# Half of the second batch's first mixture placed beside the first batch's opening

### What does this kernel compute?

```python
x = L0_attn_encoding                                  # (4, 1024, 128)
xn = _layernorm(x)
x = x + attn0(xn) + mixture0(xn)                      # the first layer: both read the same xn
xn = _layernorm(x)
x = x + attn1(xn) + ffn1(xn)                          # the second layer
# attn0:    scores = (xn @ R) @ xn.T, causal softmax, @ xn         (one head of 128)
# mixture0: 16 experts of 64 and a shared one, sigmoid scores, top 2 of 16, times 2.5
# attn1:    16 heads of 8, softmax over all keys
# ffn1:     16 causal heads of 4 with rope on rmsnorm(xn), then a mixture of 8 experts of 256, top 2
```

### Which lines change?

The second batch's tokens are loaded right behind the weights. Its front and the first nine chunks of its first mixture (one half of the tokens) are woven beside the first batch's mixture and opening, behind the first batch's own 18 chunks; the second batch keeps the other nine. The attention tiles and the mixture now add into the batch's own token buffer in place, three buffers in turn, so either may come first, and the statistics of the second norm are a step of their own (`summed`). The second batch's turned tokens lie in `tT` until GpSimd copies them to `xT0`. The wait for the weights is split in two, and GpSimd clears the key stacks after the first norm. Cut to its core:

```diff
     def in_ring(self, what, *how):
-        self.ring.append(PAIRS[len(self.ring) % 2])
+        early = what in ("front_turn", "front_logits") and how == (1,)
+        self.ring.append(PAIRS[1] if early else PAIRS[len(self.ring) % 2])
...
-                        if G % PER == 2 and b + 1 < B:
+                        if G % PER == 2 and 0 < b < B - 1:
                             self.add("x_in", b + 1)
...
+    def second_front(w):
+
+        do = lambda engine, took, item, *after: w.op(engine, item, took, *after)
+        stage = lambda name: ("front", 1, name)
+        at = chain(w, "front", 1, "DVE", (("stats0", 0.9), ("stats1", 0.9), ("moments", 1.3)))
+        at = do("ACT", 2.9, stage("moments"), at)
+        at = chain(w, "front", 1, "DVE", (("normal0", 1.3), ("normal1", 1.1)), at)
+        turned = do("DVE", 1.2, ("front_turn", 1), do("PE", 1.0, ("front_turn", 1), at))
+        at = do("DVE", 0.3, ("front_logits", 1), do("PE", 3.6, ("front_logits", 1), turned))
+        at = do("ACT", 1.6, ("front_logits", 1), at)
+        routed = chain(w, "front", 1, "DVE", (("route0", 2.1), ("route1", 1.0), ("route2", 0.9), ("route3", 1.2), ("route4", 1.6)), at)
+        return turned, routed, at
+
...
-    def mixture(w, b, which, xT, routed, halves, freed=(), mixed=None):
+    def mixture(w, b, which, xT, routed, halves, freed=(), mixed=None, part=(0, 1)):
 
         gates, ups, taken, scaled, hids, downs = [], [], [], [], [], []
-        steps, out = 2 * CHUNKS[which], []
-        for n in range(steps + 1):
+        begin, steps, out = part[0] * CHUNKS[which], (part[-1] + 1) * CHUNKS[which], []
+        for n in range(begin, steps + 1):
             if n < steps:
...
-    def opening(w, b, mixed, project, tiled):
+    def opening(w, b, half_mixed, mixed, project, tiled, routed_next=None):
 
         def do(engine, stage, took, *after):
             return w.op(engine, ("before", b, stage), took, *after)
+        if b == 0:
+            mixed = w.op("DVE", ("weights",), 0.1, mixed)
+            w.op("PE", ("weights",), 0.0, mixed)
+        first_sum = w.op("DVE", ("summed", b, 0), 0.9, half_mixed, tiled[T // 2 - 1])
+        mixed = w.op("DVE", ("summed", b, 1), 0.9, mixed, tiled[-1], first_sum)
         root = do("ACT", "moments", 2.3, do("DVE", "moments", 1.5, mixed))
         n0 = do("DVE", "normal0", 2.0, root)
         n1 = do("DVE", "normal1", 1.1, n0)
         var = do("ACT", "var_c", 0.3, n0)
-        xT = do("ACT", "turn", 1.3, do("PE", "turn", 1.0, n1, project))
-        q = do("DVE", "q", 1.3, do("PE", "q", 2.0, xT, tiled))
+        xT = do("ACT", "turn", 1.3, do("PE", "turn", 1.0, n1, project, routed_next))
+        q = do("DVE", "q", 1.3, do("PE", "q", 2.0, xT, tiled[-1]))
...
-    plan.add("weights")
+    plan.add("x_in", 1)
+    plan.add("experts")
     for b in range(B):
         w = Weave()
         xT = routed = project = joined = None
         if b:
             xT, routed, project, joined = closing(w, b - 1)
         tiled = tiles(w, b)
-        mixed, freed = mixture(w, b, 0, None, None, (tiled[T // 2 - 1], tiled[-1]))
+        if b == 1:
+            mixed, freed = mixture(w, b, 0, None, None, (None, None), part=(1,))
+        else:
+            mixed, freed = mixture(w, b, 0, None, None, (None, None))
         if b:
             mixture(w, b - 1, 1, xT, routed, (joined, joined), freed, mixed[-1])
-        opening(w, b, mixed[-1], project, tiled[-1])
+            opening(w, b, mixed[0], mixed[-1], project, tiled)
+        else:
+            xT1, routed1, scored = second_front(w)
+            more, freed = mixture(w, 1, 0, xT1, routed1, (None, None), freed, mixed[-1], part=(0,))
+            moved = w.op("POOL", ("move_x",), 2.5, xT1, mixed[-1], tiled[-1])
+            opening(w, b, mixed[0], mixed[-1], project, tiled, scored)
         w.run(plan)
         first = PER * b
-        plan.windows(b, front(b + 1) if b + 1 < B else (), w.free, w.when("max_rows", first), [w.when("stack_in", first + n) for n in range(RING)],
+        plan.windows(b, front(b + 1) if 0 < b < B - 1 else (), w.free, w.when("max_rows", first), [w.when("stack_in", first + n) for n in range(RING)],
                      [w.when("piece", first, len(PIECES[0]) - n) for n in (2, 1)])
     w = Weave()
     xT, routed, project, joined = closing(w, B - 1)
...
-        xx = sb("xx", S)
+        x_of = [sb(f"x{n}", S) for n in range(3)]
         xT0 = sb("xT0", S)
-        x1 = [sb(f"x1_{n}", S) for n in range(2)]
         xn = sb("xn", S)
...
+        def normal_of(b):
+
+            return x_of[2] if b == 1 else xn0
+
+        def turned_of(b, half=1):
+
+            return tT if (b, half) == (1, 0) else xT0
 
...
             def x_in(b):
-                if b:
-                    sp.wait_ge(s["y_used"], plan.half0[b - 1, 0] + 2)
-                sp.dma_start(view_t(xx[:]), x_view[b]).then_inc(x_loaded, 16)
+                if b >= 3:
+                    sp.wait_ge(s["y_used"], plan.half0[b - 3, 1] + 2)
+                if b == 2:
+                    sp.wait_ge(s["o0_used"], 2 * T)
+                sp.dma_start(view_t(x_of[b % 3][:]), x_view[b]).then_inc(x_loaded[b % 2], 16)
 
...
+            pool.wait_ge(s["x_norm_ready"], 2)
             for n in range(RING):
                 pool.memset(k_stack[n][:], 0.0).then_inc(s["q_cleared"], 1)
...
+                if what == "move_x":
+                    pool.wait_ge(s["ring_used"], MOVED)
+                    pool.wait_ge(s["gate_psum"], 2 * C0)
+                    pool.wait_ge(s["o0_used"], T)
+                    pool.tensor_copy(xT0[:], tT[:]).then_inc(s["x_moved"], 1)
+                elif what == "maxima":
...
+            added, attended = [0] * B, [0] * B
+
             def mixed(b, which, half):
-                tok = slice(half * HALF, (half + 1) * HALF)
+                tok, x = slice(half * HALF, (half + 1) * HALF), x_of[b % 3]
                 st.wait()
                 dve.wait_ge(s["down_done"], plan.step0[b, which] + (half + 1) * CHUNKS[which])
                 if which == 0:
-                    dve.wait_ge(s["o0_used"], b * T + (half + 1) * T // 2)
-                    dve.tensor_tensor(x1[b % 2][:, tok], xx[:, tok], bank(Y_BANK), ALU.add).then_inc(s["y_used"], 1)
-                    dve.wait_ge(s["y_used"], plan.half0[b, 0] + half + 1)
-                    half_statistics(norms[1], x1[b % 2], half)
+                    dve.wait_ge(x_loaded[b % 2], 16 * (b // 2) + 16)
+                    if attended[b]:
+                        dve.wait_ge(s["o0_used"], b * T + attended[b])
+                    added[b] += 1
+                    dve.tensor_tensor(x[:, tok], x[:, tok], bank(Y_BANK), ALU.add).then_inc(s["y_used"], 1)
                 else:
-                    dve.tensor_tensor(res[:, tok], x1[b % 2][:, tok], bank(Y_BANK), ALU.add).then_inc(s["y_used"], 1)
+                    dve.tensor_tensor(res[:, tok], x[:, tok], bank(Y_BANK), ALU.add).then_inc(s["y_used"], 1)
                     dve.wait_ge(s["y_used"], plan.half0[b, 1] + half + 1)
                     dve.sem_inc(s["out_ready"], 1)
+
+            def summed(b, half):
+
+                dve.wait_ge(s["o0_used"], b * T + (half + 1) * T // 2)
+                dve.wait_ge(s["y_used"], plan.half0[b, 0] + half + 1)
+                half_statistics(norms[1], x_of[b % 3], half)
 
...
```

More of the change, by code:

```diff
@@ L148, in gate @@
             self.step0[b, which], self.spread0[b, which], self.half0[b, which] = self.steps, self.spreads, self.halves
-            self.units_then[b, which], self.ring_then[b, which], self.evacuated_then[b, which] = self.units, len(self.ring), self.evacuated
             self.halves += 2
+        if n % CHUNKS[which] == 0:
+            at = b, which, n // CHUNKS[which]
+            self.units_then[at], self.ring_then[at], self.evacuated_then[at] = self.units, len(self.ring), self.evacuated
         self.steps += 1
@@ L370, in do @@
                     return w.op(engine, (what, b, which, n), took, *after)
-                at = do("PE", "gate", 0.88, last(taken), last(scaled), last(ups), xT if n == 0 else None, *(freed if n == 0 else ()))
+                at = do("PE", "gate", 0.88, last(taken), last(scaled), last(ups), xT if n == begin else None, *(freed if n == begin else ()))
                 gates.append(do("ACT", "gate", 0.6, at, last(scaled, 2), last(gates)))
-                ups.append(do("PE", "up", 0.0 if which == 0 and n % C0 == C0 - 1 else 1.9 if n == 0 else 0.88, at, last(scaled), routed if n == 0 else None, mixed if n == 0 else None))
+                ups.append(do("PE", "up", 0.0 if which == 0 and n % C0 == C0 - 1 else 1.9 if n == 0 else 0.88, at, last(scaled), routed if n == 0 else None, mixed if n == begin else None))
                 scaled.append(do("DVE", "up", 0.7 if which else 1.4, gates[-1], ups[-1], last(scaled), last(hids, 2)))
@@ L383, in mixture @@
                 hids.append(do("DVE", "spread", 0.7, scaled[-1], at, last(downs), last(hids)))
-            if n:
```

(93 more changed lines are left out.)

1 line of the change is left out of this document (added).

### What did one profiled run look like?

How to read it: one execution, slowest core, us unless ns; L and a number is a source line. 1 busy time by engine, 2 the same in 40 slices (tenths; PEclk the granted TensorE clock), 3 DMA queues, 4 the chain that set the end, 5 groups by cost and what they waited for, 6 DMA issues and landing times.

```text
span 2190.3 us, 33681 instructions
## 1 busy us (share of the span) xinstructions
PE 2070.0 (95%) x12072; PEld 962.2 (44%) x12072; DVE 1559.5 (71%) x2854; ACT 1218.0 (56%) x2329; POOL 130.8 (6%) x251
## 2 busy tenths in 40 slices
PE   5968999999999999998999999999999999999889
PEld 3622333435665233343666423343566533334355
DVE  5668887746779887673778888774677987867154
ACT  1323777774431677776342467777443166777621
POOL 2000011100000000110000000110000000111000
PEclk9956999999999999999999999999999998999989
DMA  4060100100042101000013210010004210000000
GB/s 156 1 173 1 30 16 26 31 2 1 1 116 64 35 5 36 16 17 1 1 58 82 44 30 16 26 31 2 1 1 116 61 25 14 21 26 17 1 0 10
DMA packets 46983, 71.75 MB, mean 33 GB/s; under 512 B 7968, under 2 KB 17120, under 8 KB 46432
## 3 DMA queue, kind: packets, MB, share of 16 engines
q1 hardware_dynamic: 46816, 69.61, 12.2%
HBM read 46.25 MB, written 22.54 MB: 31 GB/s over the span
## 4 chain that ended last, share of the span: by engine, by line
PE 87%; DVE 6%; ACT 3%; issue 2%; DMA 1%; SPq 0%; POOL 0%; DVEq 0%; ACTq 0%
PE ps L1550 18%; PE ps L1525 16%; PE ps L1494 16%; PE ps L1416 8%; PE ps L1393 8%; PE ps L1426 7%; DVE row_max L1045 3%; PE ps L1560 2%; PE ps L1345 2%; PE ps L1333 1%; ACT prob L1239 1%; PE ps L1314 1%; PE ps L1527 1%; PE ps L1339 1%; PE ps L1444 1%
## 5 line engine op out<-in xcount | busy, mean ns | idle before, releaser
L1239 ACT ACTIVATE prob<-ps 128x512 f32<-128x512 f32 (+3 forms) x1792 | 867.4, 555 | 350.5 <-PE ps L1525 261.1
L1045 DVE TENSOR_REDUCE row_max<-ps 128x1 f32<-128x1024 f32 x512 | 604.7, 1219 | 94.1 <-PE ps L1494 93.4
L1525 PE MATMUL ps<-q_stack,k_stack 96*128 96x512 bf16 (+4 forms) x1792 | 553.3, 363 | 22.8 <-ACT prob L1239 17.0
L1494 PE MATMUL ps<-k_stack,q_stack 96*128 96x512 bf16 (+4 forms) x1792 | 534.1, 373 | 17.9 <-DVE row_max L1045 8.9
L1042 DVE CUSTOM_DVE_ANT_0 tmp<-ps,const_b 128x128 f32<-128x128 f32 (+7 forms) x512 | 371.4, 756 | 131.6 <-PE ps L1494 118.2
L1550 PE MATMUL ps<-prob,v_ones 128*32 128x512 f32 (+3 forms) x3584 | 438.1, 561 | 2.5 <-ACT prob L1239 2.5
L1525 PEld LDWEIGHTS ps<-q_stack,k_stack 96*128 96x128 bf16 (+1 forms) x1792 | 172.3, 98 | 359.5 <-ACT prob L1239 230.5
L1494 PEld LDWEIGHTS ps<-k_stack,q_stack 96*128 96x128 bf16 (+1 forms) x1792 | 152.1, 99 | 362.3 <-DVE row_max L1042 94.0
L1182 ACT ACTIVATE prob<-ps 128x512 f32<-128x512 f32 x128 | 76.4, 597 | 295.6 <-PE ps L1416 295.5
L1393 PEld LDWEIGHTS ps<-wd,prob 128*128 128x128 f32 (+1 forms) x1600 | 207.1, 191 | 59.4 <-issue 39.1
L1393 PE MATMUL ps<-wd,prob 128*128 128x128 f32 (+1 forms) x1600 | 212.9, 276 | 4.1 <-DVE prob L950 4.1
(11 more groups left out here) (178 smaller groups left out, 1555.0 us busy)
## 6 DMA issues: line engine op xcount, KB each, us to landing
k_stack<-scratch_k SPq DMA_DIRECT2D x48, 256.0 KB, 6.5
q_stack<-scratch_q SPq DMA_DIRECT2D x48, 256.0 KB, 7.1
scratch_k<-tmp SPq DMA_DIRECT2D x36, 256.0 KB, 2.6
k_stack<-scratch_k SPq DMA_DIRECT2D x96, 64.0 KB, 2.2
q_stack<-scratch_q SPq DMA_DIRECT2D x96, 64.0 KB, 2.2
scratch_k<-tmp SPq DMA_DIRECT2D x36, 128.0 KB, 2.4
scratch_q<-tmp SPq DMA_DIRECT2D x12, 256.0 KB, 2.4
xx<-in_x SPq DMA_DIRECT2D x4, 512.0 KB, 4.1
```

The source lines that it names most:

```text
L1045: dve.tensor_reduce(nm[G % 2][:, t, j:j + 1], ring_pair(r)[:], AX_X, ALU.max).then_inc(s["ring_used"], 1)
L1239: act.activation(p_slot(v, j)[:, lo - at:hi - at], bank(UNIT_BANKS[u % 3])[:, 0:hi - lo], ACT.Exp, scale=SCALES[kind_of(G)]).then_inc(s["p ...
L1494: ins = pe.matmul(ring_pair(r)[:, lo:hi], queries(G, j)[:, t * P:(t + 1) * P], keys(G, j)[:, lo:hi], start=True, stop=True)
L1525: ins = pe.matmul(dst[:, 0:hi - lo], keys(G, j)[:, kc * P:(kc + 1) * P], queries(G, j)[:, lo:hi], start=True, stop=True)
```

### How long did it take before?

| engine | busy us | share |
|---|---|---|
| TensorE matmul | 2070.0 | 95% |
| VectorE | 1559.5 | 71% |
| ScalarE | 1218.0 | 56% |
| GpSimd | 130.8 | 6% |

### What was expected?

TensorE was taken to bound the second batch's opening, a chain through all engines the first opening. The terms -20 - 4 + 2.6 + 6 - 3 gave -18 to -19 us, so 2171 us, range 2161 to 2182.

### Did it help?

Change in run time: -0.31%.

The changed kernel takes 2184.06 us (median of 7 runs, 2181.13 to 2185.68); the kernel before took 2189.83 us on the same chip (7 runs, 2187.43 to 2191.53). The ratio is 0.9969, with a 95% interval of 0.9958 to 0.9980: 5.8 us less, or 0.3%. 2171 us was predicted.

A forecast was written before the change was run, and what follows sets the result against it.

The forecast's parts named there:

- The nine chunks off the second batch's opening: Second batch's opening, paced by TensorE: nine chunks fewer take 24.6 us of work away, some 20 us of it expected.
- the attention tiles' own chain: Second batch's opening: eight attention tiles form a chain that shows in places with half as many chunks beside them.
- The price of the first opening: First opening, behind the first batch's mixture: plus 2.6 us, plus 6 us and minus 3 us for the work moved there.
- The three terms: First opening: second front's turn and logits 2.6 us, VectorE operations holding up the chain 6 us, fuller TensorE clock minus 3.
- Openings of batches three and four: Openings before the third and fourth windows: the prediction has no term for them, so no change was counted.
- The second front leaving the first window: End of first window: table loads of 1.28 us each way and about 2.6 us of TensorE go, minus 4 us.

### Why the direction was right and the size was wrong

The prediction said 2171 us (2161 to 2182); 2184.06 us was measured. The direction, faster, was right; of the 18 to 19 us that the sum gave, 5.8 us came. **The main cause is a wait that the change put into every mixture and not only into the one that was split**: the first gate of a mixture's second half waits until VectorE has used every product in the ring, the PSUM pairs that take products in turn. With that wait restricted to the split mixture, the changed kernel took 2170.02 us (ratio 0.9913 to the kernel before, against 0.9969 with it). With the wait alone in the kernel before, that kernel took 2206.98 us, 16.3 us more than the 2190.7 us beside it.

Some words used below: a window is the stretch of a batch's units of scores, from the first unit to the last, and goes through the heads in groups of four; an opening is what lies between two windows; a piece is a product of queries and keys of which VectorE takes the row maxima, and a group's units need the maxima of all its pieces. A chunk is one step of gate, up, spread and down of a mixture, and its gate is a pair of matmuls.

- **The nine chunks off the second batch's opening, put at 20 of 24.6 us.** About right: it went from 208.6 to 187.8 us, and to 184.3 us in the kernel without the wait. The openings that lost no chunk also became 1.7 us shorter there, so 22.6 to 24.3 us are the chunks'. TensorE's work, 2.83 us for a chunk, was nearly all of the price, and the attention tiles' own chain hid little.
- **The price of the first opening, put at +5.6 us** (2.6 for the second front, 6 for VectorE's operations between the steps of the chain, 3 back for the clock). The sum came out: the first unit comes at 200.9 instead of 194.2 us, +6.7 us, or +4.7 us by the 198.9 us of the kernel without the wait, which is the same up to there. The three terms were not measured one by one, and the place is not the one forecast. The first piece comes at 147.5 instead of 147.0 us, so the chain in front of it hardly paid. The rest lies between the first piece and the first unit, 53.4 instead of 47.2 us, where VectorE is busy 49.6 of the 53.4 us (42.8 of 47.2 before). The granted clock over the whole stretch up to the first unit rose from 0.81 to 0.88.
- **Openings of batches three and four: put at nothing, since nothing moves there. This is the step that failed.** They became 2.8 us longer each, and 4.5 and 4.6 us shorter again without the wait. The second mixture's second half begins among the first group's pieces, so its gate waited for the maxima of the pieces already issued: TensorE stood still for 2.66 us (1.71 us in the second batch's opening), and behind the 2.66 us it ran at half clock, a gate pair in 1.76 instead of 1.02 us. Over three openings the kernel without the wait is 12.6 us shorter and as a whole 14.0 us, which is as large as the gap to the prediction. The text of the change says that the waits are asked at the start of each half; the forecast gave them no price.
- **The second front leaving the first window, put at -4 us; the window became 1.8 us longer. This step failed too.** The front's own term was not refuted: with no front and no head start the first window takes 310.8 us (312.4 us without the half's wait), with the front and no head start 317.9 us, so the front is worth some 5.5 to 7.1 us, as far as single traces can tell. But the prediction left out the other side. Before, five pieces of the second group ran in the idle time ahead of the first unit (37 pieces against 32 now); VectorE, at 1.22 us for a piece, works for the mixture there instead. With only these pieces held back in the kernel before, its first unit came 2.0 us earlier, its first window became 8.9 us longer (309.0 to 317.9 us) and the kernel took 2200.32 us, 9.6 us more. As the first window takes 309.0 and 311.5 us in two kernels that are alike up to there, the 8.9 us may be 2 or 3 us less. The two sides nearly cancel.
- The second window's +3.0 and the fourth's -3.0 us cancel. Both have the operations that they had before. What differs is how long the clock stays low some 50 us into them: in the second window about 7 us before and 14 us after the change, in the fourth about 14 us before and 7 us after. The wait alone in the kernel before also came with a second window of 317.0 us, and the held-back pieces of the first window with a third one of 317.1 us, so this differs between executions and is not known to be the change's doing.

That the kernel without the wait lands at 2170 us, so near the forecast, is partly luck. The first window missed its forecast by 7 us (+3.4 instead of -4). This was paid by an opening that gave 24.3 instead of 20 us, by openings three and four at 207 instead of 208.7 us, and by a fourth window of 309.4 instead of 312.2 us, in which the clock was low for about 4 us instead of 14. Why openings three and four became 1.7 us shorter was not isolated; TensorE's stops of 1.0 us before an up and of 0.8 us before the transposes of the second norm's tokens are gone there.

The stop stands in no row of semaphore waits; it is the idle time before the gate, marked "issue". The Trainium skill, Perfetto Trace Analysis, section "Per-instruction lifecycle: what the profiler-reported window actually captures", says that on every engine the wait for a semaphore falls outside the reported window. The trace agrees: the gate's bar of 1.76 us begins after the 2.66 us of waiting.

That TensorE runs at half clock after such a stop shows in the granted clock: 0.61 in the four microseconds behind it, 1.00 in the next four. The Trainium skill, TensorE: Matmul & The Clock Gate, section "HAM oscillation — how this bites in real kernels", describes a wait that makes the work behind it start at the lower clock; there it is a wait for data from memory, here it is one for VectorE. The traces agree in the effect for four of five stops of 2.66 or 2.67 us; behind the fifth the clock stayed at 1.00.

### What carries over to other kernels?

When a wait that stood at one point is repeated at more points, ask of each new one what is in flight there: a count of "everything issued so far" costs little behind a full stop and drains the pipeline in the middle of a stream. Work that fills an idle stretch also takes the place of what ran ahead there; look at which later group lives on that head start, and on which engine. A stage from which nothing was moved is the first place to look when a change gives less than its sum. And before a difference of one stage is explained, look at how far that stage differs between traces in which nothing in it was changed: here 0.1 us in an undisturbed opening, 3 us in a window.

### What was not expected of the hardware?

A short stop can be paid twice, and the same stop is not always. With the wait alone in the kernel before, TensorE stood still for 2.67, 2.67 and 2.66 us at the same place of three openings. Behind the first and the third the gate pair took 2.05 us at a low clock, and the first of these openings became 4.5 us longer. Behind the second the gate pair took 1.10 us at a clock of 1.00, and the opening became 2.8 us longer, the stop alone. In the changed kernel both stops of 2.66 us had the low clock behind them and cost 4.5 and 4.6 us, while the 1.71 us stop in the second batch's opening had the full clock behind it (1.10 us for the gate pair).

Five pieces of 1.22 us on VectorE, about 6 us, were worth 8.9 us of the window and 6.9 us at its end, since the units that waited for them were followed by a stretch at 0.58 and 0.56 of the clock. The same low stretch, 50 to 65 us into a window, is in every window of the five traces but the two that had those pieces ahead; its length differs between executions of the same operations, from under 4 to about 14 us.
